# Marking the second router's two best experts with eight-largest and match-and-replace, and filler products around it

### Which function is being tuned?

```python
def _L2_ffn_ref(hidden_states, gate_weight, gate_up_proj, down_proj):
    B, S, H, I, E, K = (4, 256, 256, 512, 8, 2)
    x = hidden_states.reshape(-1, h)
    router_logits = x @ gate_weight.T
    probs = jax.nn.softmax(router_logits.astype(jnp.float32), axis=-1)
    top_v, top_i = jax.lax.top_k(probs, top_k)
    top_v = top_v / top_v.sum(axis=-1, keepdims=True)
    combine_w = jnp.einsum('tke,tk->te', jax.nn.one_hot(top_i, num_experts, dtype=top_v.dtype), top_v).astype(x.dtype)
    def expert_step(acc, inp):
        gu, dp, w = inp
        gate, up = jnp.split(x @ gu.T, 2, axis=-1)
        hidden = jax.nn.silu(gate) * up
        y = hidden @ dp.T
        return (acc + w[:, None] * y, None)
    out, _ = jax.lax.scan(expert_step, jnp.zeros_like(x), (gate_up_proj, down_proj, combine_w.T))
```

### What does the change do?

The ranks are no longer computed. For each tile VectorE takes the eight largest of the eight logits, and a match-and-replace puts -3.0e38 where one of eight given values is found; the values given are the two largest logits, followed by six entries that hold 3.0e38, which GpSimd writes once, long before. A compare with the logits gives the marks. The semaphore `kup3_ready` is renamed `late_ready` and counts one more event. TensorE gets fillers (the bf16 product of 128 x 128 with 128 x 512, into bank 5) in four places: two after the first logits, five after the last, seven after the sum of the marks, and twelve ahead of the first block, where nine stood that wrote to bank 3.

```diff
--- before.py
+++ after.py
@@ -56,6 +56,7 @@
 TILES = {"": 0, "3": NT}
 COPIED = {"": 0, "3": NT - 1}
 LANED = 13
+NO_LOGIT = 3.0e38
 SUMMED = {"place": 1, "rows": 2, "dest": 3}
 RANKED = [(0, 4, 0), (4, 2, 2), (6, 2, 3)]
 
@@ -547,6 +548,7 @@
 
 
             pool.wait_ge(sem("y_done"), UNITS)
+            pool.memset(r2[:, 6:9, :, :], NO_LOGIT).then_inc(sem("late_ready"), 1)
             for t in range(3):
                 quant_rows(t, st[:, 2, :], "row_scale", "q1_ready", "q1t_ready")
             pool.wait_ge(sem("qb_in"), 32)
@@ -557,7 +559,7 @@
                 pool.tensor_tensor(x[:, t, :], x[:, t, :], b2bc[:], ALU.add).then_inc(sem("xb_ready"), 1)
             def late_exponent(i):
                 pool.tensor_scalar(euk3[:, i, :], kT[:, i, :], ubk[:, 3, i // KC, i % KC:i % KC + 1], 30.0, ALU.add, ALU.min
-                                   ).then_inc(sem("kup3_ready"), 1)
+                                   ).then_inc(sem("late_ready"), 1)
 
             def quant_hidden(t):
                 pool.wait_ge(sem("q2_scale"), t + 1)
@@ -897,7 +899,7 @@
             sigmoid_pair(2, 3)
             cond_turned(2)
             cond_turned(3)
-            act.wait_ge(sem("kup3_ready"), NBLK)
+            act.wait_ge(sem("late_ready"), NBLK + 1)
             act.activation(euk3[:], euk3[:], ACT.Exp).then_inc(sem("eu_ready"), 1)
             act.wait_ge(sem("routed"), ROUTED["lsub"])
             act.activation(r2[:, 1, :, :], r2[:, 1, :, :], ACT.Exp).then_inc(sem("cT2_ready"), 1)
@@ -1415,13 +1417,18 @@
 
 
             dve.wait_ge(sem("route_consts"), 15)
-            sq = [r2c[:, i, :, :].rearrange("p t (g h) -> p t g h", g=E2) for i in range(2)]
+            dve.wait_ge(sem("late_ready"), 1)
             for s, (first, tiles, b) in enumerate(RANKED):
                 t = slice(first, first + tiles)
                 dve.wait_ge(sem("logits_ready"), s + 1)
                 chain(dve.tensor_copy(lgs[:, t, :], bank[b][:, 0:tiles * E2].rearrange("p (t e) -> p t e", e=E2)))
-                ranks(lgs[:, t, :], low8, E2, sq[0][:, t, :, :], sq[1][:, t, :, :], r2[:, 5, t, :], tiles)
-                dve.tensor_scalar(mk[:, first + 1:first + tiles + 1, :], r2[:, 5, t, :], float(TOP2), None, ALU.is_lt
+                for i in range(first, first + tiles):
+                    ins = dve.max(r2[:, 5, i, :], lgs[:, i, :])
+                chain(ins)
+                for i in range(first, first + tiles):
+                    ins = dve.match_replace(r2[:, 4, i, :], r2[:, 5:9, i, 0:TOP2], lgs[:, i, :], -NO_LOGIT)
+                chain(ins)
+                dve.tensor_tensor(mk[:, first + 1:first + tiles + 1, :], r2[:, 4, t, :], lgs[:, t, :], ALU.not_equal
                                   ).then_inc(sem("routed"), 1)
             chain(dve.tensor_reduce(r2[:, 0, :, 0:1], lgs[:], AX.X, ALU.max))
             dve.tensor_tensor(r2[:, 1, :, :], lgs[:], per_token(0), ALU.subtract).then_inc(sem("routed"), 1)
@@ -1927,13 +1934,19 @@
                 if b:
                     ins.then_inc(sem("logits_ready"), 1)
 
+            def stay_warm(n):
+
+                keep_going(bank[5][:], n, every[:], q1w[:, 0, 0:512])
+
             pe.wait_ge(sem("rt_in"), 16)
             logits(0)
+            stay_warm(2)
             turn_cond2(2)
             logits(1)
             turn_cond2(3)
             logits(2)
             logits(3)
+            stay_warm(5)
 
 
             pe.wait_ge(sem("route_consts"), 15)
@@ -1944,6 +1957,7 @@
                 ins = pe.matmul(bank[6][:, (j - 1) * E2:(NT + 1) * E2], every[:], marks[:, 0:(NT + 2 - j) * E2],
                                 start=False, stop=(j == 1), skip_group_check=(j > 1))
             ins.then_inc(sem("summed"), 1)
+            stay_warm(7)
 
 
             for t in range(NT):
@@ -2013,7 +2027,7 @@
                     ins = pe.matmul(y_bank(b), hT2[:, b % 2, j, :], dn[:, b % RING, j, :], start=(j == 0), stop=(j == 3))
                 ins.then_inc(sem("d_done"), 1)
 
-            keep_going(bank[3][:], 9, every[:], q1w[:, 0, 0:512])
+            stay_warm(12)
             turn_block(0)
             for b in range(NB + 1):
                 if b < NB:
```

### What does the profiler show before the change?

One profiled execution on the slowest core, in us unless ns is written; L12 is line 12 of the kernel. 1 busy time (PEld: TensorE's weight loads), 2 busy tenths in 40 slices (PEclk: granted clock), 3 DMA queues, 4 the chain that ended last, 5 costly groups with the idle time before them and its releaser, 6 DMA issues.

```text
span 455.4 us, 6054 instructions
## 1 busy us (share of the span) xinstructions
PE 407.7 (90%) x1749; PEld 265.4 (58%) x1749; DVE 328.5 (72%) x620; ACT 239.2 (53%) x478; POOL 253.2 (56%) x352
## 2 busy tenths in 40 slices
PE   7798999999899989957967999999999999976895
PEld 7576787555455545535753455566655566653554
DVE  5998789999999999799874466557546311038994
ACT  6533682667667667579853233232333232339883
POOL 5474037676879996137506457856864553214641
PEclk9999999999999999989965999999999999999998
DMA  7900006456555645000115987898898885050011
GB/s 230 411 11 0 1 1 221 138 185 224 184 158 191 212 163 184 1 1 2 39 55 178 376 299 280 304 374 299 305 361 300 285 317 192 35 184 1 23 35 37
DMA packets 23665, 77.39 MB, mean 170 GB/s; under 512 B 3441, under 2 KB 7921, under 8 KB 20177
## 3 DMA queue, kind: packets, MB, share of 16 engines
q1 hardware_dynamic: 20336, 69.94, 43.5%
q0 software_dynamic: 2208, 6.03, 4.1%
q10 hardware_dynamic: 1088, 1.05, 0.7%
HBM read 71.76 MB, written 5.24 MB: 169 GB/s over the span
## 4 chain that ended last, share of the span: by engine, by line
PE 50%; DVE 28%; issue 12%; ACT 3%; POOL 3%; DMA 3%; SPq 0%; DVEq 0%; POOLq 0%; ACTq 0%
PE bank L1993 18%; PE bank L2013 10%; PE bank L1770 5%; DVE hx L1295 4%; DVE fw L1084 4%; DVE bw L1087 3%; PE bank L1615 3%; PE bank L1617 2%; PE bank L1616 2%; DVE fw L1092 2%; PE bank L2004 2%; DVE xp L1353 2%; PE bank L1692 2%; DVE gl L1574 2%; PE bank L1839 1%
## 5 line engine op out<-in xcount | busy, mean ns | idle before, releaser
L1993 PE MATMUL bank<-gu,xbT 128*128 128x512 f32 x184 | 84.6, 603 | 0.9 <-ACT xbT L920 0.9
L1770 PE MATMUL bank<-hx,w2raw 128*128 128x512 f32 x128 | 67.3, 607 | 4.6 <-DVE hx L1295 3.7
L1510 DVE TENSOR_TENSOR hm<-bank,sl 128x512 f32<-128x512 f32 x23 | 15.9, 692 | 69.3 <-PE bank L1993 37.9
L808 ACT ACTIVATE rl<-bank 128x512 f32<-128x512 f32 x64 | 38.1, 595 | 38.6 <-PE bank L1617 37.8
L1993 PEld LDWEIGHTS bank<-gu,xbT 128*128 128x128 f32 x184 | 35.2, 194 | 36.3 <-issue 33.8
L1615 PE MATMUL bank<-xlhi,w1hi 128*128 128x512 f32 x64 | 49.4, 771 | 0.0
L2013 PE MATMUL bank<-dn,hT 128*128 128x256 f32 x184 | 45.2, 389 | 3.4 <-ACT hT L931 0.8
L589 POOL DMA_INDIRECT y_rows<-yb,dest_i x23 | 25.0, 1088 | 35.4 <-ACT yb L937 34.8
L1295 DVE TENSOR_TENSOR hx<-bank,cwb 128x512 f32<-128x512 f32 x64 | 42.1, 660 | 3.1 <-ACT bank L812 3.1
L2013 PEld LDWEIGHTS bank<-dn,hT 128*128 128x128 f32 x184 | 33.1, 190 | 11.8 <-issue 8.2
L1092 DVE RECIPROCAL fw<-fw 128x256 f32<-128x256 f32 x23 | 39.8, 1732 | 0.0
(11 more groups left out here) (305 smaller groups left out, 931.7 us busy)
## 6 DMA issues: line engine op xcount, KB each, us to landing
gu<-in_gu SPq DMA_DIRECT2D x22, 1024.0 KB, 7.6
cwb<-cw_rows SPq DMA_DIRECT2D x32, 512.0 KB, 4.1
dn<-in_dn SPq DMA_DIRECT2D x23, 512.0 KB, 4.5
traw<-in_t SPq DMA_DIRECT2D x3, 1024.0 KB, 7.5
w1raw<-in_w SPq DMA_DIRECT2D x8, 256.0 KB, 4.9
w2raw<-in_w SPq DMA_DIRECT2D x8, 256.0 KB, 4.6
kT<-in_kt SPq DMA_DIRECT2D x4, 256.0 KB, 4.5
x<-in_x SPq DMA_DIRECT2D x2, 512.0 KB, 6.4
```

Of the source, the lines that this page charges most:

```text
L808: act.activation(rl[:, u % 3, :], bank[u % 4][:], ACT.Relu).then_inc(sem("r_ready"), 1)
L1770: pe.matmul(bank[4 + s][:], w2raw[:, e // 4 % 2, e % 4, :], hx[:, 0, u % 4, :], start=(e == 0), stop=(e == E0 - 1), skip_group_check=True) ...
L1993: ins = pe.matmul(bank[2 * (b % 2) + up][:], xbT[:, b % 2, k, :], gu[:, b % RING, k, up * I2:up * I2 + I2], start=(k == 0), stop=(k == KC ...
```

### How fast was the old version?

| what | value |
|---|---|
| measured time, median of 3 | 456.5 us (455.32 to 456.54) |
| span of the profiled execution | 455.4 us |
| TensorE busy | 407.7 us (90%) |
| VectorE busy | 328.5 us (72%) |
| ScalarE busy | 239.2 us (53%) |
| GpSimd busy | 253.2 us (56%) |
| chain that ended last | TensorE 50%, VectorE 28%, issue 12% |

### What did the forecast say?

TensorE was taken to bound the kernel on both sides of this place, but not in it; 0.1 to 1.0 us from the marks and 1.5 from the blocks, about 2.1 us, gave 454.4 us, range 452.7 to 456.7.

### Did it help?

Run time stayed within half a per cent, down by 0.44%.

The changed kernel takes 454.95 us, median of 11 runs (452.05 to 456.25); the kernel before took 456.72 us, median of 11 runs beside it (455.17 to 457.4). The ratio is 0.9956, 95% interval 0.9937 to 0.9976, so 0.44% or about 2.0 us faster (the two medians lie 1.8 us apart). A second set on another occasion gave 0.9945 (0.9916 to 0.9975).

What follows compares the result with a forecast made beforehand.

Steps and rivals of the forecast that it cites:

- the marking: VectorE's marking of the router logits: the shorter marking was to gain 0.1 to 1.0 us in the likeliest outcome.
- the clock: TensorE's clock at the first expert block: full clock back before 249.2 us was to save 1.5 us.
- A group of two tiles marked in 1.1 us: VectorE's marking of two logit tiles: the new instructions were to take about 1.1 us in place of 1.9.
- The cap by the logits: Logits end at 234.79 us at low clock, so marks come at 235.9 at the earliest, 1.0 us sooner.
- the likeliest case: Clock dips in the logits, is back before the first block: 0.1 to 1.0 plus 1.5, about 2.1 us, 454.4 us.
- a clock held throughout: Full clock from logits to first block: marks near 235.1 us save 1.9 us; 3.4 us in all, 453.1 us.
- Five fillers stand in the way of the sum: After the last logits, five fillers at half clock run until 236.99 us, leaving 0.1 us of the marks' gain.
- The first block at full clock, 1.5 us: First expert block: 3.0 us of work at half clock shrink by 1.5 us if full clock returns before 249.2.
- The gather was not in the sum: The gather lies on the path to the first expert block; the forecast gave it no term of its own.
- The memory fill on GpSimd: GpSimd's fill was to fall into a long wait and cost nothing.

### Why was the prediction right, and which of its steps missed?

The forecast was 454.4 us, faster; 454.95 us and 0.9956 of the time before were measured. Direction and size held, the size partly by luck: the forecast gave the marking 0.1 to 1.0 us and the clock 1.5, and the experiments give the marking more (about 1.5) and the fillers less (about 0.9), and the two errors nearly cancel.

**The main cause is the shorter marking on VectorE.** With the eight-largest and match-and-replace marking alone, and the old fillers, the kernel took 0.9968 of the time before (0.9943 to 0.9993), about 1.5 us where the whole change gained 2.0. In its trace the sum of the marks starts 3.85 us after the last turn of the tokens, against 6.01 before: 2.16 us shorter. With the fillers alone it was 6.01 us again and the kernel took 0.9981 (0.9958 to 1.0005), about 0.9 us less at the best estimate. The two parts add up to 0.51%, against 0.44% and 0.55% in two measurements of the whole. The intervals of the two parts overlap, so their times alone don't rank them. The mean granted clock helps: it stayed at 0.977 with the marking alone (12 runs; 0.977 in 31 runs of before) and rose to 0.982 with the fillers alone. Among the runs at an equal clock of 0.980 or 0.981, which are few, the marking alone took 453.33 us on average (3 runs), the fillers alone 455.29 (6) and the kernel before 455.15 (12).

**A group of two tiles marked in 1.1 us: right.** The logits are marked in three groups, of four, two and two tiles. The last group took 1.05 us in the changed kernel (copy at 233.27, marks done at 234.32), in place of 1.74 us from copy to marks before. Each match-and-replace of 8 columns is a load of 82 ns and a replace of 151 ns, and the pairs start 0.14 to 0.15 us apart. The Trainium skill, "VectorE: DVE Perf Modes", section "Two Vector instructions with no wait between them", counts it as two instructions, and the trace agrees. The three groups back to back take 3.48 us (230.84 to 234.32) in place of 5.61 (231.33 to 236.94).

**The cap by the logits: wrong.** The forecast held that the marks can't come earlier than the last logits allow. It took the end of the logits from the one profile of before, in which the clock fell at about 231.7 us and the last 16 products took 3.25 us, and so allowed the marks only 1.0 us at that clock. Those 16 took 2.13 us with the marking alone and no new filler, though TensorE's products up to there are the same as before; they took 2.20 and 1.91 us in two profiles of the changed kernel, and 1.91 to 2.29 in the four profiles of other variants. Where the clock fell differed from run to run. The one profile of before was an unusual one: its mean granted clock was 0.970, and only 4 of 49 later runs of that kernel were at 0.970 or lower. With the shorter marking the logits held VectorE up by 0.14 us in one profile, where they took 2.29, and by less in the others. The marking's term in the likeliest case (0.1 to 1.0 us) was mis-sized: the marking is worth up to 2.16 us. The forecast had given that size only to the case of a clock held throughout.

The Trainium skill, "TensorE: Matmul & The Clock Gate", section "What's actually happening", says that the number of products that run at the lower clock varies between runs of the same kernel. The 2.20 and 1.91 us of two executions of the changed kernel agree with it; one profile doesn't fix the number.

**Five fillers stand in the way of the sum: right at half clock only.** These are the five behind the last logits. In the first profile of the changed kernel they took 2.29 us, and the sum started 0.85 us after the marks were done. In the second they ran at the full clock in 1.24 us and cost nothing: the sum started 0.15 us after the marks, as with the marking alone. Without them the kernel took 0.9932 and 0.9934 of the time before, below the whole change both times; the intervals overlap.

**The first block at full clock, 1.5 us: right in size, not in every run.** Its eight products took 3.70 us in place of 5.18 in the second profile of the changed kernel, with the fillers alone, and in both profiles without the five. With the marking alone and the nine old fillers they took 5.14 us. The forecast assumed that a clock regained before the gather stays. In the first profile of the changed kernel, the slowest run of its set (456.25 us), the clock was back at 236 us, the twelve fillers therefore ended at 244.08, and the idle 3.04 us until the gathered rows came took it away again: 6.02 us for the eight products, more than before the change. The second profile comes from a run of 452.6 us, below the median of its set (454.28); how often the clock is lost there, two profiles don't tell. Twenty-two fillers in place of the twelve closed that wait and gave the 3.70 us, but held the rows back by about 0.7 us (an estimate), and the kernel took 0.9969 of the time before, no better than the change.

**The gather was not in the sum.** From the row table to the turn of the first rows it took 4.87 us in the profile of before and 5.11 to 5.80 in the two of the changed kernel; 5.27 with the marking alone and 5.31 with the fillers alone. With a single profile of before it may be scatter; the cause stays open. The memory fill on GpSimd took 0.26 us between two waits, of 5.42 and 1.70 us, and cost nothing, as forecast.

### What carries over to other kernels?

Shorten the dependent chain first: with the shorter marking the sum of the marks came 1.4 to 2.2 us sooner with and without fillers, since each small VectorE step replaced was on the path. Fillers are an instruction stream in order, so size them for the half clock where something short follows, and for the full clock where a long transfer follows; one count can't fit both, and where they outlast the wait they are the wait. When a change is worth less than half a per cent, the time has to carry the verdict and several profiles the mechanism, because the fall of the clock moves from run to run: on one occasion the runs of the kernel before at a mean granted clock of 0.980 or 0.981 took 455.15 us on average (12 runs) and those at 0.974 or lower 457.24 (14 runs), a larger step than the change itself.

### What did the runs show of the hardware that was not expected?

- The clock can fall while TensorE is busy with fillers. In the second profile of the changed kernel TensorE was busy for 2.00 of the 2 us from 240 to 242 and the granted clock there was 0.59; before that it had been busy for 0.20 us of the two from 236 to 238, and for 1.84 of the two from 238 to 240, both at the full clock. If the idle stretch was the cause, which no run isolates, its price came later than the idle time.
- Four times fewer columns barely shorten the two instructions: the eight-largest of 8 columns took 152 ns against 176 for 32 columns in the first router, the replace 151 against 176.

```profile
L1426 DVE MAX8 r<-lgs x8: 150/152/170, 231.1 to 233.6; 128x8 f32<-128x8 f32 x8
...
L1255 DVE MAX8 top<-rt x8: 174/176/195, 57.5 to 58.2; 128x8 f32<-128x32 f32 x8
```

- A full clock ahead of a wait can leave the work behind it slower. The same twelve fillers took 2.75 us in one profile, left 3.04 us idle, and the block behind them took 6.02 us; in the other they took 4.44 us at a lower clock, left 0.66 us idle, and the block took 3.70 us.
